# Cross-attention on eight cores: score rounds split into two halves over three PSUM banks, a ring of four banks, and a new order of the products

## What was changed

Each score round becomes two halves, one for each half of the queries: four matmuls into one bank, then one exponential of 128 x 512 (64 in all instead of 32). Scores rotate over three banks, the ring gets four. Batch 1's key products go through the ring, the context of batch 1 is loaded in two halves by SyncE, right behind the early weights and behind batch 0's stacks, instead of in one piece by ScalarE's queue. Query groups 1 to 3 take a ring bank each, with the bias added by ScalarE and VectorE at the read instead of three matmuls with a row of ones. The first stretch of `spend` matmuls has 23 instead of 18. The table of products is new: batch 1's first two key products stand ahead of the first `m`. GpSimd makes the bfloat16 identities first, and splits three experts' weights instead of five (in part) ahead of the last slot's shift, the others later.

```diff
 V_BK, V_MQ, V_R = 0, 1, 2
-V_LN1W, V_LN1B, V_LN2W, V_LN2B, V_CB, V_D, V_NW, V_FCB, V_BV, V_BQ, V_BQL = 4, 5, 6, 7, 8, 11, 13, 15, 19, 20, 21
-NV = 22
+V_LN1W, V_LN1B, V_LN2W, V_LN2B, V_CB, V_D, V_NW, V_FCB, V_BV, V_BQ, V_BQL = 4, 5, 6, 7, 8, 11, 13, 15, 19, 20, 24
+NV = 28
 
...
 ORDER = (
-    "q0.1 v0.0 m2 v0.1 m4 K1.0 m2 K1.1 m2 K1.2 m1",
-    "t0.0 m2 S0.0 m2 K1.3 m1 v0.2 m2 S0.1 S0.2 m1 P0.0 m1",
-    "t1.0 m1 S0.3 P0.1 v0.3 m1 S1.0 m1 P0.2 m1 P0.3 S1.1 m2 S1.2 m1 P1.0 m1 P1.1 S1.3",
-    "t2.0 m1 P1.2 m1 S2.0 m1 P1.3 m1 v1.0 m1 S2.1 m1 P2.0 m1",
-    "t3.0 S2.2 m1 S2.3 m2 P2.1 m1 S3.0 m1 P2.2 m1 P2.3 m1 S3.1 v1.1 m1 S3.2 m1 P3.0 m1",
-    "t4.0 S3.3 m1 P3.1 m1 S4.0 m1 v1.2 m1 P3.2 P3.3 m1 S4.1 m2 P4.0",
-    "t5.0 S4.2 m1 S4.3 m1 v1.3 P4.1 m1 S5.0 m1 P4.2 P4.3 m1 S5.1 m2 S5.2 m1 P5.0",
-    "t6.0 S5.3 P5.1 m2 S6.0 P5.2 P5.3 m1 S6.1 m1 S6.2 P6.0 P6.1 S6.3",
-    "t7.0 P6.2 P6.3 S7.0 S7.1 f0.0 S7.2 P7.0 S7.3 i1.0 P7.1 P7.2 P7.3 f1.1",
+    "K0.0 K0.1 K0.2 x0.0 K0.3 q0.0",
+    "q0.1 q0.2 K1.0 K1.1 m2 q0.3 v0.0 m2 v0.1 m4 K1.2 m2 v0.2 m1",
+    "t0.0 m2 S0.0 S0.1 m2 K1.3 m1 S0.2 S0.3 m1 v0.3 S0.4 m1 P0.0 m1 S0.5 m2",
+    "t1.0 S0.6 P0.1 m1 S0.7 S1.0 m1 S1.1 m2 P0.2 P0.3 m1 S1.2 S1.3 m2 S1.4 P1.0",
+    "t2.0 m1 S1.5 P1.1 S1.6 m1 S1.7 m2 S2.0 P1.2 P1.3 S2.1 m1 S2.2 m1 v1.0 S2.3 m1 S2.4 m1 P2.0",
+    "t3.0 m1 S2.5 S2.6 m2 S2.7 P2.1 m1 S3.0 S3.1 m1 P2.2 P2.3 m1 S3.2 S3.3 m1 v1.1 m1 S3.4 m1 S3.5",
+    "t4.0 P3.0 P3.1 S3.6 m1 S3.7 m2 S4.0 P3.2 P3.3 m1 S4.1 m1 S4.2 v1.2 v1.3 S4.3 S4.4",
+    "t5.0 S4.5 m3 P4.0 P4.1 S4.6 m1 S4.7 m1 S5.0 m2 S5.1 P4.2 P4.3 S5.2 S5.3 m2 S5.4 m1 P5.0",
+    "t6.0 S5.5 S5.6 P5.1 m1 S5.7 m1 S6.0 m2 S6.1 P5.2 P5.3 S6.2 S6.3 f0.0 S6.4 S6.5 P6.0",
+    "t7.0 S6.6 S6.7 P6.1 S7.0 S7.1 P6.2 P6.3 S7.2 S7.3 S7.4 P7.0 S7.5 i1.0 S7.6 S7.7 P7.1 P7.2 P7.3 f1.1",
 )
...
 
-    order = [("D", 18, 0), ("K", 0, 0), ("K", 0, 1), ("x", 0, 0), ("K", 0, 2), ("K", 0, 3), ("q", 0, 0)]
+    order = [("D", 23, 0)]
     for line in ORDER:
...
 SCRIPT = script()
-RING = [what for what in SCRIPT if what[0] not in "SPKD"]
+RING = [what for what in SCRIPT if what[0] not in "SPD" and what[:2] != ("K", 0)]
 RING_AT = {what: n for n, what in enumerate(RING)}
-NRING = 3
+NRING, NSCORE = 4, 3
+HALVES = 2 * ROUNDS
 
...
 def by_act(what):
-    return what[0] in "xtv"
+    return what[0] in "xtvK"
 
...
 
+            def load_context1(half):
+                ks = slice(0, 2 * CH) if half == 0 else slice(2 * CH, LK)
+                sp.dma_start(ctx_in[:, 1, ks], A["ctx"][:, 1, ks]).then_inc(s_ctx1[half], 16)
+
             sp.dma_start(wkey[:], A["wkey"]).then_inc(s_wk, 16)
...
             sp.dma_start(ctx_in[:, 0, 2 * CH:], A["ctx"][:, 0, 2 * CH:]).then_inc(s_ctx0[1], 16)
-            sp.dma_start(bq[:], A["bq"]).then_inc(s_bq, 16)
             sp.wait_ge(s_ctx0[0], 16)
             sp.dma_start(wvq[:], A["wvq"]).then_inc(s_wvq, 16)
+            load_context1(0)
             sp.wait_ge(s_ones0, 1)
...
                 stack_half(sp, half, 2)
+            load_context1(1)
             shift_rows(slice(1, G))
...
 
+            pool.wait_ge(s_early, 16)
+            pool.tensor_tensor(ident_bf[:], ident, times_one([P, P]), ALU.mult).then_inc(s_pconst, 1)
+            pool.wait_ge(s_pconst, 5)
+            pool.tensor_scalar(nident_bf[:], ident_bf[:], -1.0, None, ALU.mult).then_inc(s_pconst, 1)
             pool.wait_ge(s_xn, 1)
...
             low_ctx(3)
-            pool.wait_ge(s_early, 16)
-            pool.tensor_tensor(ident_bf[:], ident, times_one([P, P]), ALU.mult).then_inc(s_pconst, 1)
-            pool.wait_ge(s_pconst, 5)
-            pool.tensor_scalar(nident_bf[:], ident_bf[:], -1.0, None, ALU.mult).then_inc(s_pconst, 1)
 
...
 
-                pool.wait_ge(s_ctx1, 16)
+                pool.wait_ge(s_ctx1[c // 2], 16)
                 pool.wait_ge(s_filled, RING_AT["v", 0, ROUNDS - 1] + 1)
...
             def split_keys(c):
-                pool.wait_ge(s_kfull, c + 1)
+                emptied(pool, ("K", 1, c))
                 ks = new_chunk(c)
...
 
-            emptied(pool, ("q", 0, 1))
+            emptied(pool, ("q", 0, 3))
             masked_queries(pool, 0, slice(1, G)).then_inc(s_qm, 1)
...
             split_ctx(3)
+            expert_hi(0)
+            shift(4)
+            expert_lo(0)
             pool.wait_ge(s_mid, 16)
...
             pool.tensor_tensor(xres[:], x[:], rows[:, R_BO:R_BO + P], ALU.add).then_inc(s_xres, 1)
-            expert_hi(0)
-            shift(4)
-            expert_lo(0)
-            split_expert(1)
+            expert_hi(1)
             shift(5)
-            split_expert(2)
-            expert_hi(3)
+            expert_lo(1)
+            expert_hi(2)
             shift(6)
-            expert_lo(3)
-            split_expert(4)
+            expert_lo(2)
             pool.tensor_tensor(bv_all[:], ones_mat[:], vec(V_BV).to_broadcast([P, P]), ALU.mult).then_inc(s_bv, 1)
...
             scaled_by_channel()
-            split_expert(5)
+            split_expert(3)
+            split_expert(4)
             pool.memset(euler[:], float(np.exp(1.0))).then_inc(m_dec, 1)
...
             pool.tensor_tensor(decay[:], euler[:], dt_da[:], ALU.pow).then_inc(m_dec, 1)
-            split_expert(6)
+            split_expert(5)
             power(4, slice(3, 4))
...
             pool.tensor_tensor(acc0[:], acc0[:], rows[:, R_PB:R_PB + P], ALU.add).then_inc(m_acc0, 1)
-            split_expert(7)
+            split_expert(6)
             power(6, slice(5, 6))
...
             pool.tensor_tensor(pow_out[:, 6:8], top[:, 0:2], exponents[:, 6:8], ALU.pow).then_inc(s_powers, 1)
+            split_expert(7)
 
...
                     pe.matmul(bank[:, 0:256], spin[:, 0:P], spin[:], start=True, stop=True)
-
-            def queries(out, weights, g):
-                pe.matmul(out, weights, xnT[:], start=True, stop=False)
-                return pe.matmul(out, bq[:, g, :], ones_mat[0:1, :], start=False, stop=True)
 
...
                 elif kind == "q":
-                    pe.wait_ge(s_pconst, 4)
-                    pe.wait_ge(s_bq, 16)
                     pe.wait_ge(s_wvq, 16)
-                    for g in range(G - 1):
-                        last = queries(o[:, P * g:P * g + P], wq[:, g, :], g + 1)
+                    last = pe.matmul(o[:, 0:P], wq[:, i - 1, :], xnT[:], start=True, stop=True)
+                elif kind == "K":
+                    ks = new_chunk(i)
+                    pe.wait_ge(s_ctx1[i // 2], 16)
+                    last = pe.matmul(o[:, 0:ks.stop - ks.start], wk, ctx_in[:, 1, ks], start=True, stop=True)
                 elif kind == "v":
...
 
-            def keys(b, c):
+            def keys(c):
                 ks = new_chunk(c)
-                if b == 0:
-                    pe.wait_ge(s_wk, 16)
-                    pe.wait_ge(s_ctx0[c // 2], 16)
+                pe.wait_ge(s_wk, 16)
+                pe.wait_ge(s_ctx0[c // 2], 16)
+                pe.matmul(ps[:, SCORE_BANK + c, 0:ks.stop - ks.start], wk, ctx_in[:, 0, ks],
+                          start=True, stop=True).then_inc(s_keys, 1)
+
+            def scores(s, u):
+
+                r, p = divmod(u, 2)
+                n = HALVES * s + u
+                if n < NSCORE:
+                    pe.wait_ge(s_klo, n + 1)
                 else:
-                    pe.wait_ge(s_ctx1, 16)
-                    pe.wait_ge(s_klo, c + 1)
-                pe.matmul(ps[:, SCORE_BANK + c, 0:ks.stop - ks.start], wk, ctx_in[:, b, ks],
-                          start=True, stop=True).then_inc(s_keys, 1)
-
-            def scores(s, r):
-                n = ROUNDS * s + r
-                if n >= 2:
-                    pe.wait_ge(s_exp, n - 1)
-                if n < 2:
-                    pe.wait_ge(s_kfull, 2 * n + 2)
+                    pe.wait_ge(s_exp, n - NSCORE + 1)
                 emptied(pe, ("t", s, 0))
+                rows_ = slice(64 * p, 64 * p + 64)
                 for k in tiles_of(r):
-                    for p in range(2):
-                        rows_ = slice(64 * p, 64 * p + 64)
-                        last = pe.matmul(ps[0:keys_of(k), SCORE_BANK + 2 * (n % 2) + p, P * (k % 4):P * (k % 4) + P],
-                                         keys_stack(s)[rows_, k * P:k * P + keys_of(k)], q_sc[rows_, s % 2, :],
-                                         start=True, stop=True)
+                    last = pe.matmul(ps[0:keys_of(k), SCORE_BANK + n % NSCORE, P * (k % 4):P * (k % 4) + P],
+                                     keys_stack(s)[rows_, k * P:k * P + keys_of(k)], q_sc[rows_, s % 2, :],
+                                     start=True, stop=True)
                 last.then_inc(s_score, 1)
...
                 pe.wait_ge(s_init, 3)
-                pe.wait_ge(s_exp, n + 1)
+                pe.wait_ge(s_exp, 2 * n + 2)
+                if n == 0:
+                    pe.wait_ge(s_klo, NCH)
                 emptied(pe, ("v", b, r))
...
 
-            def keys(b, c):
+            def keys(c):
 
```

(63 more changed lines are left out.)

## What the kernel has to compute

```python
# per core: x is (2, 64, 128), ctx_1024 is (2, 1601, 128); 16 heads of 8
q = split_heads(layernorm(x) @ Wq.T + bq)
k = split_heads(ctx_1024 @ Wk.T + bk)
v = split_heads(ctx_1024 @ Wv.T + bv)
scores = jnp.einsum('bhqd,bhkd->bhqk', q, k) / np.sqrt(HEAD_DIM)
weights = jax.nn.softmax(scores, axis=-1)
out = jnp.einsum('bhqk,bhkd->bhqd', weights, v)
x = x + out.transpose(0, 2, 1, 3).reshape(b, -1, D_MODEL) @ Wo.T + bo
...
# then a Mamba-2 block and an MLP (state 64, 4 heads of 64, 4 taps), each with a residual
x = x + _mamba2(_layernorm(x, ln1_w, ln1_b), ...)
x = x + _mlp(_layernorm(x, ln2_w, ln2_b), fc_w, fc_b, proj_w, proj_b)
...
# then a mixture of 8 experts, the 2 most distant centroids of each token
h = jax.nn.silu(xs @ Wg[e] + bg[e]) * (xs @ W1[e] + b1[e])
out = out + we[:, e:e + 1] * (h @ W2[e] + b2[e])
```

## Baseline

| what | value |
|---|---|
| time, median of 3 runs | 107.13 us (106.91 to 107.5) |
| profiled execution's own time | 107.85 us |
| its span, slowest core (core 2) | 106.0 us |
| its other cores | 101.6 to 105.6 us |
| PE busy, of the span | 94.8 us (90%) |
| DVE busy | 67.3 us (63%) |
| ACT busy | 60.2 us (57%) |
| POOL busy | 62.0 us (59%) |

### Profiler output for the unedited kernel

How to read it: one execution, slowest core, us unless ns; L and a number is a source line. 1 busy time by engine, 2 the same in 40 slices (tenths; PEclk the granted TensorE clock), 3 DMA queues, 4 the chain that set the end, 5 groups by cost and what they waited for, 6 DMA issues and landing times.

```text
span 106.0 us, 3461 instructions; the slowest of 8 cores (101.6 to 106.0 us)
## 1 busy us (share of the span) xinstructions
PE 94.8 (90%) x1303; PEld 68.7 (65%) x1303; DVE 67.3 (63%) x178; ACT 60.2 (57%) x120; POOL 62.0 (59%) x93
## 2 busy tenths in 40 slices
PE   5857969999999999999999797979989898999990
PEld 3525734325566656676756575668869596999990
DVE  5326655579879789787968039556154135988781
ACT  3174532256879687967998593206624281765740
POOL 1018993199758787979799999551952951200000
PEclk9999975599999999999999999999999999999999
DMA  1984864589088884637047333200000000000000
GB/s 21 250 232 83 323 221 160 190 198 234 10 335 226 305 259 172 199 126 212 26 65 229 132 138 135 92 0 0 0 6 0 0 0 6 0 3 0 6 0 25
DMA packets 5097, 12.25 MB, mean 116 GB/s; under 512 B 819, under 2 KB 1779, under 8 KB 5082
## 3 DMA queue, kind: packets, MB, share of 16 engines
q1 hardware_dynamic: 4650, 10.67, 32.2%
q10 hardware_dynamic: 432, 1.36, 4.6%
HBM read 8.79 MB, written 0.07 MB: 84 GB/s over the span
## 4 chain that ended last, share of the span: by engine, by line
PE 76%; DVE 7%; DMA 5%; issue 4%; POOL 3%; ACT 2%; SPq 0%; DVEq 0%; POOLq 0%
PE ps L714 15%; PE ps L625 11%; PE ps L692 7%; PE ps L679 6%; PE ps L852 5%; DMA x<-in_x 5%; PE ps L837 3%; PE ps L754 3%; PE ps L843 3%; POOL pow_out L415 3%; PE ps L838 3%; PE ps L573 2%; PE ps L642 1%; PE ps L575 1%; PE ps L574 1%
## 5 line engine op out<-in xcount | busy, mean ns | idle before, releaser
L1053 DVE TENSOR_REDUCE half_max<-ps 128x1 f32<-128x401 f32 x64 | 33.5, 570 | 9.2 <-PE ps L625 8.6
L916 ACT ACTIVATE probs<-ps 128x1024 f32<-128x1024 f32 (+1 forms) x32 | 26.7, 864 | 5.6 <-PE ps L692 5.3
L625 PE MATMUL ps<-k_stack,q_m 64*128 64x401 bf16 x64 | 18.5, 355 | 1.6 <-DVE q_terms L1046 1.0
L714 PE MATMUL ps<-probs,values 128*32 128x192 f32 (+2 forms) x448 | 17.4, 271 | 1.4 <-issue 1.4
L714 PEld LDWEIGHTS ps<-probs,values 128*32 128x32 f32 (+1 forms) x448 | 11.5, 109 | 6.9 <-issue 4.3
L580 PE MATMUL ps<-spin 128*128 128x256 bf16 x86 | 12.5, 300 | 1.2 <-DVE spin L995 1.2
L692 PE MATMUL ps<-q_sc,k_stack 64*128 64x128 bf16 (+1 forms) x208 | 13.1, 219 | 0.2 <-issue 0.2
L487 POOL TENSOR_TENSOR w_lo<-wgu,w_hi 128x684 bf16<-128x684 f32 x8 | 11.9, 1488 | 0.5
L625 PEld LDWEIGHTS ps<-k_stack,q_m 64*128 64x128 bf16 x64 | 5.5, 94 | 9.4 <-DVE half_max L1053 4.2
L580 PEld LDWEIGHTS ps<-spin 128*128 128x128 bf16 x86 | 9.1, 110 | 3.1 <-DVE spin L995 1.2
L987 ACT ACTIVATE gate<-ps,bgu 114x128 f32<-114x128 f32 x24 | 8.1, 366 | 5.0 <-PE ps L843 5.0
(11 more groups left out here) (195 smaller groups left out, 174.3 us busy)
## 6 DMA issues: line engine op xcount, KB each, us to landing
wgu<-in_wgu SPq DMA_DIRECT2D x8, 342.0 KB, 5.6
w<-in_w SPq DMA_DIRECT2D x2, 690.0 KB
ctx_in<-in_ctx ACTq DMA_DIRECT2D x1, 800.5 KB, 6.6
k_stack<-k_hi SPq DMA_DIRECT2D x2, 400.2 KB, 3.0
k_full<-in_cw SPq DMA_DIRECT2D x1, 768.0 KB, 5.8
k_stack<-k_hi SPq DMA_DIRECT2D x6, 100.1 KB, 2.0
mid<-in_mid SPq DMA_DIRECT2D x1, 456.0 KB, 6.1
ctx_in<-in_ctx ACTq DMA_DIRECT2D x1, 401.0 KB, 5.0
```

Of the source, the lines that this page charges most:

```text
L625: last = pe.matmul(o[:, 0:CH], q_m[rows_, b, g].rearrange("p r q -> p (r q)"), keys_stack(a)[rows_, chunk(c)], start=True, stop=True)
L714: last = pe.matmul(ps[32 * group:32 * group + 32, SUMS_BANK, cols], values[0:m, b, k, VW * g + at:VW * g + at + 32], probs[0:m, n % NPROB, ...
L916: nc.scalar.activation(probs[0:m, n % NPROB, 0:k, :].rearrange("p k (h c) -> p h k c", h=2), ps[0:m, bank:bank + 2, 0:P * k].rearrange("p ...
L1053: dve.tensor_reduce(half_max[:, a % 2, p, c:c + 1], o[:, 0:CH], AX.X, ALU.max).then_inc(s_by_dve, 1)
```

## Timing with the edit

Run time went up by 2.9%.

The changed kernel takes 111.38 us (median of 4 runs, 110.03 to 112.8) against 107.28 us: ratio 1.029, 95% interval 1.022 to 1.036. It is slower, and the whole interval lies on that side. The profiled execution took 110.03 us.

A forecast was written before the change was run, and what follows sets the result against it. The slowest core was taken to set the time, with attention tight on TensorE, VectorE and ScalarE behind that. 107.1 - 3.5 - 1.5 + 2.5 = 104.6 us, taken as 104.9, between 103.2 and 108.1.

The forecast's parts named there:

- The early fall of the clock disappears: Between 12 and 24 us, more early TensorE work keeps every core's clock up: about -3.5 of core 2's 4.2 us excess.
- The last shift comes earlier: Last slot's shift no longer waits behind two experts' splits on GpSimd, so the attention's tail begins earlier: -1.5 us at most.
- The halves cost 2.5 us: In the attention, split exponentials add 3.5 and about 1.1 us on ScalarE, mostly hidden; TensorE loses pairing: +2.5 us on the path.
- The strongest way to slower: Some core's clock still falls; halves cost 4.6 us against at most 1.5 and 2 us gains: 108.2 us; slower overall 0.25.

## Review

### Why the prediction was wrong

The prediction was 104.9 us, faster, and no more than 108.1 us. Measured were 111.38 us against 107.28 us, ratio 1.029 (1.022 to 1.036).

The main cause is a part that the prediction counted as a gain. The change moved GpSimd's splits of the experts' weights from ahead of the attention's last shift to behind it. With those splits put back in their old order, and the rest of the change kept, the ratio fell to 1.005 (1.000 to 1.011). With the new order of the splits alone, in the kernel before, it was 1.040 (1.028 to 1.052). So of 2.9% the splits make about 2.3 points (1.0287 - 1.0054), and the rest of the change comes out about even. Why the second run gives more than these 2.3 points was not settled; on its cores that kept their clock the splits cost 2.6 us (105.6 against 103.0 us on average).

They cost time in two ways, both behind the attention, where all eight cores needed 37.2 us from its last sum to the end, and now need 38.7 to 41.5 us:

- *Order on GpSimd.* The layer norm asks GpSimd for a power at 67.3 us on core 1, and gets it begun at 68.56 us, since a split of 1.48 us started at 67.08 us. Up to 1.2 us are lost: TensorE is idle for 1.8 us instead of 0.6 us. On three cores its clock falls to 1.2 GHz for 3.4 us right behind the idle stretch; there the way to the experts is 2.6 to 2.9 us longer, on the others 0 to 1.2 us.
- *Two engines at one memory port.* Expert 7's split now starts with VectorE's subtraction of one column, which took 1.28 us instead of 0.16 us. The stretch of the experts grew from 17.2 to 18.7 or 18.8 us on every core, and with that split held back until the tokens' weights for the experts were made it was 17.2 or 17.3 us again, though the kernel's time did not fall with this edit alone (ratio 1.031, 1.020 to 1.042). The Trainium skill, page "SBUF — State Buffer", section "SBUF: two separate sides", says that a VectorE operation with two operands in SBUF and a GpSimd operation that reads SBUF take one pair of ports in turn, whole instructions at a time; the trace agrees, for the subtraction ends at 92.13 us and the split at 92.12 us.

The steps of the prediction, one by one:

- *The early fall of the clock disappears, -3.5 us.* The first half was right: the granted clock of the slowest core between 12 and 24 us went from about 0.72 to 1.00, and the row maxima of slot 0 came at 18.4 us on the latest core instead of 21.9 us, which is the 3.5 us of the forecast. The second half failed: the gain was given back before the attention ended. Slot 5's maxima came at 45.4 to 46.9 us, where the cores that had kept their clock before had them at 43.4 to 44.9 us and the others at 46.7 to 47.7 us, and the attention of the slowest core ended at 69.0 us against 68.8 us. In seven of eight cores TensorE stood still for 1.5 to 2.9 us at 37 to 41 us, behind a late fetch of its own instructions. Six cores saw the clock fall at 32 to 41 us, four of them at 32 to 34 us, ahead of that stop; TensorE had stood idle there for 0.6 to 1.2 us at a time, in part for the load of batch 1's low keys. The step took the gain of a stage for a gain at the end.
- *The last shift comes earlier, -1.5 us.* Wrong, and this is the step that failed most. There was almost nothing to gain: in the kernel before, GpSimd began the last shift 0.1 to 0.5 us after the maxima were ready, and 0.1 us with the new order. The forecast had taken the 2.7 us of a split as its measure. Core 7 before, then core 2 with the new order of the splits alone:

```profile
54.52 0.16 DVE L1058 TENSOR_REDUCE row_max<-half_max 128x2 f32<-128x8 f32 x1
...
55.05 0.23 POOL L474 TENSOR_SCALAR shiftT<-row_max 128x2 bf16<-128x2 f32 x1
```

```profile
54.05 0.16 DVE L1059 TENSOR_REDUCE row_max<-half_max 128x2 f32<-128x8 f32 x1
...
54.30 0.23 POOL L474 TENSOR_SCALAR shiftT<-row_max 128x2 bf16<-128x2 f32 x1 [2.47 <-DVE row_max L1059]
```

  And the step priced only what leaves GpSimd ahead of the shift, not where the same work lands. With the splits' new order alone the attention ended no earlier on cores whose clock never fell (64.6 and 66.2 us against 64.5 to 66.9 us), while what follows it took 2.3 to 2.5 us more.
- *The halves cost 2.5 us.* Too much, as far as it was measured: with the halves alone the kernel took 109.05 us against 107.69 us, 1.4 us by the medians, and on cores that kept their clock 103.2 us against 102.9 us on average. Durations were right (599 ns for an exponential of 128 x 512, 586 ns forecast), but of 4.6 us more on ScalarE 2.1 us were seen, as neighbours overlap. The loss that was expected from matmuls that no longer alternate between the query halves did not come: they kept TensorE busy for 10.0 us instead of 10.8 us. What the halves cost beside the new table and the three banks was not measured.
- *The strongest way to slower* was a clock that still falls, with the halves at full cost, 108.2 us. It had neither mechanism of the loss in it, nor did the range.

Open is how large the late fetch is in the sum. It is not in the 2.3 points of the splits: with the splits back in their old order the stop was there too, 2.0 to 3.1 us on seven cores. With three loads moved later, no stop was left at 38 us in five cores, one of 0.7 us in a sixth, and 1.5 and 2.3 us in two, but a new stop of 1.7 to 3.1 us stood near 50 us in six cores, and the kernel took 113.94 us; a kernel without either was not made. The Trainium skill, page "Runtime: NRT & Kernel Launch", section "Instruction fetch mechanics", says that instructions come in blocks of 16 KiB over a DMA queue of the engine and that crossing a block is mostly hidden. The block size is that of the trace, 16,384 bytes; at this one block the crossing was not hidden.

### What to carry to other kernels

Work that is taken off an engine ahead of one milestone lands behind it: before calling it a gain, list what that engine is asked for there, and whether it was idle when the request came (here the power began 0.03 us after the question, with idle time of 1.2 us before it). Compare the cores' milestones stage by stage, as an early gain can be given back by the next stage. And read a short operation's duration beside what the other engines do at that moment: 1.28 us for one column, where it took 0.16 us before, holds a wait.

### What the runs showed of the hardware that was not expected

- TensorE can stop for want of instructions. The stops of 1.5 to 2.9 us stand as "issue" in the chain, in the middle of a row of equal matmuls. In seven cores they came behind the same instruction. In most cores they moved from 38 to 50 us when three loads were moved.
- A one-column VectorE operation took 1.27 or 1.28 us in every core and run in which GpSimd's split of 1.33 us started beside it, and 0.16 us in every other.
